# Three-layer GRU graph network on one core: order of GpSimd's, ScalarE's and VectorE's work in the first and last item of a pair

### What is the reference?

```python
def _gru_cell(inp, h, w_ih, w_hh, b_ih, b_hh):
    gi = inp @ w_ih.T + b_ih
    gh = h @ w_hh.T + b_hh
    i_r, i_z, i_n = jnp.split(gi, 3, axis=-1)
    h_r, h_z, h_n = jnp.split(gh, 3, axis=-1)
    r = jax.nn.sigmoid(i_r + h_r)
    z = jax.nn.sigmoid(i_z + h_z)
    n = jnp.tanh(i_n + r * h_n)
    return (1.0 - z) * n + z * h

h0 = jnp.maximum(_layernorm(x, axis=-1), 0.0)
A = (adj != 0).astype(x.dtype)
h = h0
for i in range(3):
    m = jnp.einsum('bnd,de->bne', h, weight[i])
    aggr = jnp.einsum('bst,bsd->btd', A, m)
    h = _gru_cell(aggr, h, w_ih, w_hh, b_ih, b_hh)
return x + h
```

### What was edited?

In the border items GpSimd's list has `ta_low` of T4 ahead of `state_lo`, ScalarE's has the first reset gate ahead of `state_hi` (with the wait for `h_new` kept ahead of both), and VectorE's has `corner_sum` ahead of the candidate gate of block (0, 0). In the very first item of the program GpSimd takes `ln_lo` of the second graph after `ta_low` of T4, and VectorE takes the two shared sums ahead of the low parts of the last raw weights.

```diff
@@ GpSimd, first_item
                 ta_low(0, 0, T3)
-                ln_lo(0, 1)
                 formh_low(3)
                 form_low(3)
                 ta_low(0, 0, T4)
+                ln_lo(0, 1)
                 sum_h0(0, 1, True)
@@ GpSimd, item
-                state_lo(*before(p, q))
-                ta_low(p, q, T4)
+                if q in (0, ITEMS - 1):
+                    ta_low(p, q, T4)
+                    state_lo(*before(p, q))
+                else:
+                    state_lo(*before(p, q))
+                    ta_low(p, q, T4)
@@ ScalarE, item
-                state_hi(*ended, first)
-                act.wait_ge(rz11_ready, items(p, q))
-                r_gate(a_ps, 0, 0)
+                if q in (0, ITEMS - 1):
+                    act.wait_ge(h_new, items(*ended))
+                    act.wait_ge(rz11_ready, items(p, q))
+                    r_gate(a_ps, 0, 0)
+                    state_hi(*ended, first)
+                else:
+                    state_hi(*ended, first)
+                    act.wait_ge(rz11_ready, items(p, q))
+                    r_gate(a_ps, 0, 0)
@@ VectorE, first_item
+                shared_sum(0, 0)
+                shared_sum_n(0, 0)
                 rawh_low_last()
                 raw_low_last(0)
-                shared_sum(0, 0)
-                shared_sum_n(0, 0)
@@ VectorE, item
+                if q in (0, ITEMS - 1):
+                    corner_sum(p, q)
                 dve.wait_ge(n11_ready, items(p, q))
                 gate_n(p, q, 0, 0, an_ps)
                 pre_n(p, q, 0, 0, an_ps)
                 if offset:
                     ln_offset(p + 1, (q - 2) // 2)
-                corner_sum(p, q)
+                if q not in (0, ITEMS - 1):
+                    corner_sum(p, q)
                 corner_sum_n(p, q)
```

### What does the profiler show before the change?

The page is one execution under the profiler, slowest core; times in us unless marked ns, Lnnn a source line. Parts: engine busy times, 40 slices in busy tenths (PEclk is TensorE's granted clock), DMA queues, the critical chain, the costliest instruction groups (busy, mean ns, idle before and its releaser), DMA issues.

```text
span 1780.6 us, 37307 instructions
## 1 busy us (share of the span) xinstructions
PE 1696.5 (95%) x13739; PEld 1338.2 (75%) x13739; DVE 1547.0 (87%) x2801; ACT 1274.6 (72%) x2502; POOL 1030.7 (58%) x820
## 2 busy tenths in 40 slices
PE   7899999999999999999999999999999999999997
PEld 4677777777777787777777778777777877777775
DVE  7888988889898898988889898898988989888877
ACT  6677676867777777676767767677677776868674
POOL 5547466565655657566465655646556475654642
PEclk9999999999999999999999999999999999999998
DMA  5234333433243434333433333433333342433231
GB/s 156 76 73 106 73 83 92 99 91 88 62 115 76 104 81 99 74 86 89 101 89 95 60 97 94 95 84 75 103 82 97 84 107 70 86 89 75 45 78 48
DMA packets 337870, 154.80 MB, mean 87 GB/s; under 512 B 270672, under 2 KB 321104, under 8 KB 337744
## 3 DMA queue, kind: packets, MB, share of 16 engines
q1 hardware_dynamic: 337744, 152.88, 35.7%
HBM read 69.47 MB, written 16.78 MB: 48 GB/s over the span
## 4 chain that ended last, share of the span: by engine, by line
PE 31%; DVE 29%; issue 16%; POOL 14%; ACT 8%; DMA 2%; DVEq 0%; SPq 0%; ACTq 0%; POOLq 0%
PE agg_ps L1362 5%; PE agg_ps L1364 5%; POOL hT_lo L476 4%; POOL ta_lo L482 4%; DVE r_sb L985 4%; DVE r_sb L977 3%; DVE n_sb L964 3%; PE b_ps L1315 2%; POOL nat_lo L518 2%; DVE ta_sb L930 2%; DVE n_sb L970 2%; PE b_ps L1318 2%; PE b_ps L1317 2%; DVE pn_ps L1023 2%; ACT r_sb L627 2%
## 5 line engine op out<-in xcount | busy, mean ns | idle before, releaser
L482 POOL TENSOR_TENSOR ta_lo<-ta_sb,ta_hi 128x256 f16<-128x256 f32 x384 | 311.1, 812 | 158.1 <-ACT ta_hi L613 157.4
L476 POOL TENSOR_TENSOR hT_lo<-hT,hT_hi 128x1024 f16<-128x1024 f32 x95 | 202.2, 2128 | 296.3 <-ACT hT_hi L608 296.3
L1362 PE MATMUL agg_ps<-mask,nat_hi 128*128 128x512 f16 x768 | 291.3, 379 | 5.4 <-DMA nat_lo<-hT_lo 5.4
L1364 PE MATMUL agg_ps<-mask,nat_lo 128*128 128x512 f16 x768 | 291.4, 379 | 0.0
L488 POOL TENSOR_TENSOR th_lo<-th_sb,th_hi 128x512 f16<-128x512 f32 x96 | 118.3, 1233 | 260.2 <-ACT th_hi L618 260.2
L608 ACT ACTIVATE hT_hi<-hT 128x1024 f16<-128x1024 f32 x95 | 100.4, 1057 | 169.9 <-DVE hT L995 169.6
L1315 PE MATMUL b_ps<-th_hi,wh_hi 128*128 128x256 f16 x576 | 157.7, 274 | 51.7 <-POOL ta_lo L482 42.3
L627 ACT ACTIVATE r_sb<-stage,bsum,gate_unscale 128x256 f32<-128x256 f32 x96 | 57.4, 598 | 170.5 <-DVE stage L1028 170.5
L637 ACT ACTIVATE n_sb<-n_sb,bih_sb,gate_unscale 128x512 f32<-128x512 f32 (+1 forms) x193 | 155.8, 808 | 27.3 <-DVE n_sb L970 26.7
L930 DVE SCALAR_TENSOR_TENSOR ta_sb<-agg_ps,c_sb 128x256 f32<-128x256 f32 x192 | 80.6, 420 | 100.8 <-ACT agg_hi L646 99.1
L613 ACT ACTIVATE ta_hi<-ta_sb 128x256 f16<-128x256 f32 x384 | 158.1, 412 | 4.2 <-DVE ta_sb L930 3.4
(11 more groups left out here) (237 smaller groups left out, 6156.1 us busy)
## 6 DMA issues: line engine op xcount, KB each, us to landing
adj_in<-adj SPq DMA_DIRECT2D x32, 1024.0 KB, 7.8
x_in<-x SPq DMA_DIRECT2D x32, 512.0 KB, 4.1
x_out<-x SPq DMA_DIRECT2D x32, 512.0 KB, 5.0
out<-x_out SPq DMA_DIRECT2D x31, 512.0 KB, 3.2
nat_hi<-hT_hi SPq DMA_TRANSPOSE x64, 3.1
nat_lo<-hT_lo SPq DMA_TRANSPOSE x64, 3.1
stage<-w_t SPq DMA_DIRECT2D x3, 256.0 KB, 5.9
stage<-wih_t SPq DMA_DIRECT2D x2, 384.0 KB, 4.0
```

What stands on the lines that cost most here:

```text
L476: pool.tensor_tensor(hT_lo[m][(l + 1) % 2][:, :, :], hT[m][:, :, :], hT_hi[m][(l + 1) % 2][:, :, :], ALU.subtract).then_inc(h_lo_ready, 1)
L482: pool.tensor_tensor(ta_lo[:, k, :], ta_sb[:, k, :], ta_hi[:, k, :], ALU.subtract).then_inc(ta_lo_ready[k], 1)
L1362: pe.matmul(agg_ps[:, j, :], nat_hi[m][:, j, c, :], mask[m][:, c, :], start=c == 0, stop=False)
L1364: mm = pe.matmul(agg_ps[:, j, :], nat_lo[m][:, j, c, :], mask[m][:, c, :], start=False, stop=c == SC - 1)
```

### How long did it take before?

| | before |
|---|---|
| time, median of 3 runs | 1778.93 us (1778.88 to 1782.56) |
| profiled execution, its own time | 1782.46 us |
| span of its trace | 1780.6 us |
| TensorE (PE) busy | 1696.5 us, 95% |
| VectorE (DVE) busy | 1547.0 us, 87% |
| ScalarE (ACT) busy | 1274.6 us, 72% |
| GpSimd (POOL) busy | 1030.7 us, 58% |
| granted clock of TensorE, mean | 0.995 |

### What happened to the run time?

The edit cost 4.6% of the run time.

The changed kernel takes 1861.41 us (median of 4 runs, 1860.16 to 1862.80) against 1779.82 us of before: ratio 1.0456, 95% interval 1.0438 to 1.0474. It is 82 us slower.

What follows compares the result with a forecast made beforehand. TensorE is busy 95% of the span, so the prediction held that time falls only where its waits fall. From 1778.9 us it took 39 us for border items and 3 us for the first item: 1737 us, range 1731 to 1750.

Steps and rivals of the forecast that it cites:

- TensorE's wait for T4's low part would vanish: Border items: T4's products no longer wait for GpSimd's low part, 31 waits of 1.36 us each, 42.3 us in all.
- the whole 39 us: Gain over 31 border items: 42.3 us of waits given back, less some 3 us for waits that come up behind.
- the low part alone is worth about 0.7 us an item: Border items: T4's low part put ahead, without the earlier corner sum, gives only about 0.7 us, as the corner sum ends at 901.50.
- what is put back: Border items: final state's parts and candidate gate (one sum of 0.68 us later) use the slack of TensorE's stall, shifting forward with it.
- the state's first difference: Border item shown: the state difference ends at 898.91, so the corner sum can end at 899.6, 1.9 us earlier.
- The named way to a slower time: Corner sum's 0.68 us delays the candidate gate; the stall moves to the next item, growing 0.7 us, 31 times: 1800 us; slower 0.02.
- The first item, 3 us: First item: the shared sum no longer stands behind the last weights' low parts; 3 us of its 8.0 us of waits go.

### Why was the prediction wrong?

The main cause: in the changed kernel GpSimd's low parts (and in item 0 its sum of the final state) run with hardly a gap beside four VectorE operations that read two operands from SBUF (the candidate gate and pre-activation of block (1, 1) and two block sums of the state), and in the rows shown the later of two that overlap is held until the other ends. These four of VectorE's groups took 102 us more in the run, about 3.3 us in each border item, and TensorE stalls behind them: its wait for the low part of the next item's aggregate, which VectorE writes later in its list, went from 9.1 to 87.4 us. It is shown from both sides. With the order kept and GpSimd made to wait until VectorE is past the four, they fell back to 0.42 to 0.48 us each and the time from 1861.41 to 1792.83 us. With the kernel before unchanged but for one GpSimd subtraction of about 1.2 us in GpSimd's idle stretch, the time rose from 1780.06 to 1882.51 us (one run).

Point by point:

- **That TensorE's wait for T4's low part would vanish**: right. It went from 42.3 us to 1.2 us. In the run where GpSimd waits for VectorE, the step from item 5 to item 0 takes 17.08 us against 18.40, 1.3 us less, and 1.36 us was predicted for a border item. The step from item 0 to item 1 is 0.9 us longer there, though, and no run gave back the whole 39 us: the fastest, with the corner sum put back, is 25 us below before.
- **That the low part alone is worth about 0.7 us an item, since the corner sum ends the wait next**: right. With GpSimd's order alone the kernel took 1758.98 us, 21 us less, or 0.68 us in each of 31 border items, and TensorE then waited for the corner sum (19.3 us).
- **That what is put back (the final state's parts, the candidate gate) feeds the next item out of the slack that TensorE's stall left, and moves forward with it**: this is the step that failed. It moved operations in time and kept their durations. GpSimd's work moved too, relative to VectorE's, and the idle stretch of 1.42 us in which VectorE's four operations had run was gone. The sum of 39 us gained lacked a term of 102 us on VectorE. Even the state's first difference, from whose end the corner sum was timed, took 1.15 us in place of 0.68, beside T4's low part in its new place.
- **The trace before already bore the warning.** In an item 5 of the kernel before, the new state's update took 2.11 us beside GpSimd's start-state sum (895.11 to 897.23); in the next item, where GpSimd's sum had ended before it began (915.04 and 915.41), the same operation took 1.22 us. The timeline was read for order and ends, not for the same operation at two durations.
- **The named way to a slower time, the corner sum's 0.68 us that moves the stall to the next item, 1800 us**: the stall did move there (87.4 us for the aggregate's low part), but not for that reason. In the run with GpSimd held back the corner sum stays ahead and that wait is 6.3 us. With the corner sum alone put back the kernel took 1755.37 us: it is the trigger, because ScalarE's gates follow it and GpSimd's low part of T1 and T3 follows them. In the change that part starts between 0.15 us ahead of VectorE's candidate gate of block (1, 1) and 0.16 us behind it in nearly all border items; with the corner sum back it starts 0.71 us behind the gate, and in the kernel before 1.21 us.
- **The clock was not in the sum.** After 19 of the 31 stalls for the aggregate's low part behind the border items (2.3 to 3.2 us long) TensorE's granted clock was 0.50, mostly for about 3 us. TensorE is busy 32.5 us longer for the same matmuls, so of the 77.7 us between the spans 45.2 us are idle time and 32.5 us slower matmuls.
- **The first item, 3 us**: the step was there and did not last; no run shows the 3 us. Item 1's aggregate came 3.6 us earlier (54.21 against 57.81 us), and item 2's at the same time again (77.65 against 77.42). VectorE then waits for the start state of the second graph, GpSimd's sum. Waits of the kernel after (total us, times, longest us):

```profile
DVE th_sb L923 <- POOL hT L470: 4.3, 2, 3.6
...
POOL hT L470 <- DMA hT_lo<-nat_lo: 4.2, 2, 3.2
```

  The sum waits for a transfer that starts only after `ln_lo`, which the change put behind T4. With GpSimd's new order in the border items alone, and the first item as it was, item 2's aggregate came at 76.80 us, no later; with the change's first item and GpSimd held back in the border items it came at 76.61 us.

The Trainium skill, "SBUF — State Buffer", sections "Who interferes with whom" and "SBUF: two separate sides", says that a VectorE instruction with two SBUF inputs contends with a GpSimd instruction that reads SBUF, and that whichever issues first keeps the shared port for its whole instruction. The traces agree: in the changed kernel a VectorE operation of 0.41 us took 2.34 us beside a GpSimd operation of 2.30 us that had started 0.24 us earlier. By that rule the prediction would have had to check the overlap of the two lists before it moved either.

What stays open: ScalarE's new order (the reset gate ahead of the state's high part) was not tried alone, nor the corner sum ahead with only GpSimd's low part of T1 and T3 held back. So it is not shown how much of the 82 us hangs on ScalarE's order.

### What carries over to other kernels?

Idle time of GpSimd beside VectorE operations with two SBUF operands is not free room: before an operation of either is moved, lay the two timelines over each other and look for the same operation at two durations. When a reordering leaves the instruction count alone and an engine's busy time rises, compare the mean of one per group and form first; it leads to the cause faster than the waits. A change of several parts can hold a good part and a bad one: here GpSimd's order alone gives 21 us, and with ScalarE's and the first item's 25 us, where the whole costs 82 us.

### What did the runs show of the hardware that was not expected?

One GpSimd operation of 1.2 us (1.16 for the same size and kind in the kernel before), put into GpSimd's idle stretch of 1.42 us, cost about 3 us in each border item (from item 5 to 0 and from 0 to 1 the run took 21.76 and 21.10 us against 18.40 and 18.33). Each engine's next operation comes up while the other's is still running, so they take turns: three VectorE operations in a row took 1.49, 1.37 and 2.34 us in place of 0.47, 0.41 and 0.41.

The wait goes either way: in the run where GpSimd waits for VectorE, its low part of T1 and T3 took 2.15 us in place of 1.16 us, beside VectorE's mask (2.52 us; 1.22 us in the change, where GpSimd was idle). The mask reads one operand, from SBUF, so it is not only operations with two that are held. Nor does the start alone decide it: in the run with the corner sum put back, a VectorE pre-activation that started 0.02 us behind GpSimd's low part (893.22 and 893.20) ran at its own 0.41 us, and the low part took 1.45 us. Operations with one operand in PSUM were not touched: the candidate pre-activation from `pn_ps`, of the same size, took 0.43 us (894.06) in the midst of that low part (893.20 to 894.65), and 0.42 us on average before and after.
